# Attention, layer norm and an FP4 feed-forward block on eight cores: block clamps and a weight division move from VectorE to GpSimd

### Which function is being tuned?

```python
def attn(y):                     # y: (8, 2048, 256)
    q = (y @ Wq + bq) / sqrt(256); k = y @ Wk + bk; v = y @ Wv + bv
    w = softmax(causal(q @ k.T)); return (w @ v) @ Wo + bo

def fp4_quant_dequant(x):        # along the last dim, in blocks of 16
    scale = maximum(max(abs(xb)) / 6.0, 1e-12)
    xn = xb / scale              # snapped to 0, .5, 1, 1.5, 2, 3, 4, 6
    return snap(xn) * sign * scale

def fp4_linear(x, w): return einsum('bsk,nk->bsn', quant(x), quant(w))
def ffn(x): return fp4_linear(silu(fp4_linear(x, w_gate)) * fp4_linear(x, w_up), w_down)

x = layernorm(y + attn(y)); out = layernorm(x + ffn(x))   # w_gate, w_up: 704x256; w_down: 256x704
```

### What does the change do?

1. The two small clamps of SECOND and DOWN (`w_bounds`) go from VectorE to GpSimd; those of FIRST stay on VectorE. Their reciprocal now waits for GpSimd.
2. The division of FIRST and of SECOND goes from VectorE to GpSimd. The one of FIRST is the first big pass of GpSimd.
3. The block maxima of SECOND move on VectorE from slot 0 to the head, to the place where the division of FIRST stood; those of DOWN from slot 3 to slot 1, the reciprocal of DOWN from slot 4 to the end of slot 2.
4. The passes of GpSimd move together: FIRST divided, SECOND's clamps, FIRST added, the first residual pass, FIRST rounded and scaled; slot 1 the residual pass, DOWN's clamps, SECOND divided; slot 2 DOWN divided; slot 3 the residual pass, SECOND added, rounded and scaled; slot 5 the same for DOWN (before: added and rounded in slot 6, scaled in slot 7).
5. ScalarE's magnitude of SECOND moves from the end of slot 1 to slot 3, that of DOWN from slot 5 to slot 4, and in their slot both stand ahead of the wait for the row maximum and the exponentials. VectorE's magic clamps move from slot 2 to 3 (SECOND) and from slot 6 to 4 (DOWN).
6. For x, the clamp goes to GpSimd (`x_bounded`), where it stands behind h's division, and VectorE's reciprocal stands one slot later than before in the program: behind the first `rest_of_p` of the slot that divides the tile. VectorE keeps only the maxima at the end of the slot before.

```diff
-SECOND_MAX_SLOT, SECOND_INVERSE_SLOT, SECOND_DIVIDE_SLOT, SECOND_SIZE_SLOT, SECOND_ADD_SLOT, SECOND_SCALE_SLOT = 0, 0, 1, 1, 2, 3
-DOWN_MAX_SLOT, DOWN_INVERSE_SLOT, DOWN_DIVIDE_SLOT, DOWN_SIZE_SLOT, DOWN_ADD_SLOT, DOWN_SCALE_SLOT = 3, 4, 4, 5, 6, 7
+SECOND_INVERSE_SLOT, SECOND_DIVIDE_SLOT, SECOND_SIZE_SLOT, SECOND_ADD_SLOT = 0, 1, 3, 3
+DOWN_MAX_SLOT, DOWN_DIVIDE_SLOT, DOWN_SIZE_SLOT, DOWN_ADD_SLOT = 1, 2, 4, 5
...
+        def w_bounds(eng, n):
+            sixth = -SIXTH / NUDGE
+            eng.wait_ge(w_quant[n], W_MAX)
+            eng.tensor_scalar(wscale[:, n, :], winv[:, n, :], sixth, 6e-12 * sixth,
+                              ALU.mult, ALU.min).then_inc(w_quant[n], 1)
+            eng.wait_ge(w_quant[n], W_SCALE)
+            eng.tensor_scalar(winv[:, n, :], winv[:, n, :], SIXTH * NUDGE, 1e-12 * NUDGE,
+                              ALU.mult, ALU.max).then_inc(w_quant[n], 1)
...
                 if s == -1:
+                    w_divided(pool, FIRST)
+                    w_bounds(pool, SECOND)
                     w_added_magic(pool, FIRST)
+                    residual(0)
                     w_rounded_magic(pool, FIRST)
                     w_scaled(pool, FIRST)
...
+            def x_bounded(m):
+                wait(pool, x_max_set, after(m))
+                pool.tensor_scalar(xsize[:, m % 4, :], xsize[:, m % 4, :], SIXTH * NUDGE, 1e-12 * NUDGE,
+                                   ALU.mult, ALU.max).then_inc(x_size_set, 1)
...
                 if m4 is not None and m4 < LAST:
                     hv_divided(pool, m4)
                 for m in x_at_slot(s):
+                    x_bounded(m)
+                for m in x_at_slot(s):
                     xv_divided(pool, m)
...
-            residual(0)
             weights(-1)
...
                 copy_p(prev, 3)
+                if s == SECOND_SIZE_SLOT:
+                    size_of_w(SECOND)
+                if s == DOWN_SIZE_SLOT:
+                    size_of_w(DOWN)
                 if t is not None:
                     act.wait_ge(max_done, after(t))
...
             rest_of_work(*first_work[3], psB)
-            w_divided(dve, FIRST)
+            w_maxima(SECOND)
...
-                if s == DOWN_INVERSE_SLOT:
-                    w_inverse(DOWN)
-                if s == DOWN_ADD_SLOT:
+                if s == DOWN_SIZE_SLOT:
                     w_magics(dve, DOWN)
...
             def x_inverse(tile):
-                wait(dve, x_scale, after(tile, 3, 1))
-                wait(dve, xscale_set, after(tile - 4))
+                wait(dve, x_size_set, after(tile))
                 if tile >= 4:
                     wait(dve, *x_at(tile - 4, 1))
-                dve.tensor_scalar(xsize[:, tile % 4, :], xamax[:, :], SIXTH * NUDGE, 1e-12 * NUDGE,
-                                  ALU.mult, ALU.max).then_inc(x_scale, 1)
-                wait(dve, x_scale, after(tile, 3, 2))
-                dve.reciprocal(xinv[:, tile % 4, :], xsize[:, tile % 4, :]).then_inc(x_scale, 1)
+                dve.reciprocal(xinv[:, tile % 4, :], xsize[:, tile % 4, :]).then_inc(x_inv_set, 1)
...
                 rest_of_p(prev, 0)
+                for m in x_at_slot(s):
+                    x_inverse(m)
                 rest_of_p(prev, 1)
...
+                if s == DOWN_DIVIDE_SLOT:
+                    w_inverse(DOWN)
...
                 for m in x_at_slot(s + 1):
                     x_maxima(m)
-                    x_inverse(m)
```

More of the change, by code:

```diff
@@ L138, in program @@
         ve, rstd = sb("ve", [P, SLOTS, 2]), sb("rstd", [P, SLOTS, 2])
-        xamax = sb("xamax", [P, H // BLOCK])
         xinv, xsize = (sb(n, [P, 4, H // BLOCK]) for n in ("xinv", "xsize"))
@@ L212, in program @@
         ln1 = sem("ln1")
-        x_scale = sem("x_scale")
+        x_max_set = sem("x_max_set")
+        x_size_set = sem("x_size_set")
+        x_inv_set = sem("x_inv_set")
         h_scale = sem("h_scale")
@@ L421, in xv_divided @@
         def xv_divided(eng, m):
-            wait(eng, x_scale, after(m, 3))
+            wait(eng, x_inv_set, after(m))
             eng.tensor_tensor(blocks(xv[:, m % 2, :]), blocks(nx1[:, m % N_SLOTS, :]), spread(xinv[:, m % 4, :], H // BLOCK),
@@ L825, in step @@
                     copy_w(n)
-                if s == SECOND_SIZE_SLOT:
-                    size_of_w(SECOND)
-                if s == DOWN_SIZE_SLOT:
-                    size_of_w(DOWN)
                 for m in x_at_slot(s):
@@ L893, in w_inverse @@
             def w_inverse(n):
-                sixth = -SIXTH / NUDGE
-                dve.wait_ge(w_quant[n], W_MAX)
-                dve.tensor_scalar(wscale[:, n, :], winv[:, n, :], sixth, 6e-12 * sixth,
-                                  ALU.mult, ALU.min).then_inc(w_quant[n], 1)
-                dve.wait_ge(w_quant[n], W_SCALE)
-                dve.tensor_scalar(winv[:, n, :], winv[:, n, :], SIXTH * NUDGE, 1e-12 * NUDGE,
-                                  ALU.mult, ALU.max).then_inc(w_quant[n], 1)
                 dve.wait_ge(w_quant[n], W_DIV)
@@ L939, in _ @@
             w_maxima(FIRST)
+            w_bounds(dve, FIRST)
             w_inverse(FIRST)
@@ L951, in weights @@
             def weights(s):
-                if s == SECOND_MAX_SLOT:
-                    w_maxima(SECOND)
                 if s == SECOND_INVERSE_SLOT:
                     w_inverse(SECOND)
-                if s == SECOND_DIVIDE_SLOT:
-                    w_divided(dve, SECOND)
                 if s == SECOND_ADD_SLOT:
@@ L1056, in x_maxima @@
                 wait(dve, nx1_set, after(tile))
-                block_max(x_scale, nx1[:, tile % N_SLOTS, :], xamax[:, :])
+                wait(dve, xscale_set, after(tile - 4))
+                wait(dve, x_inv_set, after(tile - 4))
+                block_max(x_max_set, nx1[:, tile % N_SLOTS, :], xsize[:, tile % 4, :])
             def x_inverse(tile):
-                wait(dve, x_scale, after(tile, 3, 1))
-                wait(dve, xscale_set, after(tile - 4))
+                wait(dve, x_size_set, after(tile))
                 if tile >= 4:
                     wait(dve, *x_at(tile - 4, 1))
-                dve.tensor_scalar(xsize[:, tile % 4, :], xamax[:, :], SIXTH * NUDGE, 1e-12 * NUDGE,
-                                  ALU.mult, ALU.max).then_inc(x_scale, 1)
-                wait(dve, x_scale, after(tile, 3, 2))
-                dve.reciprocal(xinv[:, tile % 4, :], xsize[:, tile % 4, :]).then_inc(x_scale, 1)
+                dve.reciprocal(xinv[:, tile % 4, :], xsize[:, tile % 4, :]).then_inc(x_inv_set, 1)
             def maximum(t, prev, m4):
```

13 lines of the change are left out of this document (7 added, 6 removed).

### Where does the old version spend its time?

One profiled execution on the slowest core, in us unless ns is written; L12 is line 12 of the kernel. 1 busy time (PEld: TensorE's weight loads), 2 busy tenths in 40 slices (PEclk: granted clock), 3 DMA queues, 4 the chain that ended last, 5 costly groups with the idle time before them and its releaser, 6 DMA issues.

```text
span 307.2 us, 5146 instructions; the slowest of 8 cores (303.9 to 307.2 us)
## 1 busy us (share of the span) xinstructions
PE 274.8 (89%) x1873; PEld 257.5 (84%) x1873; DVE 239.7 (78%) x517; ACT 162.2 (53%) x344; POOL 145.9 (47%) x136
## 2 busy tenths in 40 slices
PE   4896499997697999799999999999799889999963
PEld 3785489896696979599998989989799889999952
DVE  0279989789669594968879697896839999998893
ACT  2244256561643667457293774838435545555443
POOL 3006958429704056564636456254536455444512
PEclk9799699999799999999999999999999999999999
DMA  4950010101000000000000000000000000000001
GB/s 121 269 201 0 0 34 5 34 2 34 0 2 0 2 11 0 0 3 9 2 9 3 3 23 2 26 2 3 25 2 26 19 17 19 17 17 20 18 34 53
DMA packets 9195, 8.20 MB, mean 27 GB/s; under 512 B 1553, under 2 KB 8914, under 8 KB 9170
## 3 DMA queue, kind: packets, MB, share of 16 engines
q1 hardware_dynamic: 8352, 7.87, 8.4%
q10 hardware_dynamic: 818, 0.00, 0.1%
HBM read 5.31 MB, written 2.10 MB: 24 GB/s over the span
## 4 chain that ended last, share of the span: by engine, by line
PE 57%; DVE 30%; ACT 4%; issue 4%; DMA 2%; POOL 1%; DVEq 0%; SPq 0%; ACTq 0%; POOLq 0%
PE psS L1203 9%; PE psS L1204 9%; PE psS L1207 9%; PE psO L1203 6%; PE psO L1207 6%; PE psO L1204 6%; DMA probs<-in_L_attn_Wk 2%; DVE xsize L1064 2%; PE psA L1341 2%; DVE hamax L994 2%; ACT probs L818 2%; DVE ffn L1038 2%; DVE chunk_max L1085 2%; PE psA L1390 2%; DVE pT_lo L973 2%
## 5 line engine op out<-in xcount | busy, mean ns | idle before, releaser
L1203 PE MATMUL psO<-v_hi,pT_hi 128*128 128x256 f32 x136 | 39.6, 291 | 1.8 <-DVE pT_lo L973 1.6
L818 ACT ACTIVATE probs<-psS,exp_bias 128x128 f32<-128x128 f32 (+15 forms) x16 | 18.7, 1170 | 38.9 <-DVE exp_bias L1097 38.8
L1207 PE MATMUL psO<-v_hi,pT_lo 128*128 128x256 f32 x136 | 38.6, 284 | 0.0
L1204 PE MATMUL psO<-v_lo,pT_hi 128*128 128x256 f32 x136 | 38.5, 283 | 0.0
L1203 PE MATMUL psS<-wgu_hi,xT_hi 128*128 128x352 f32 x96 | 31.9, 332 | 1.6 <-DVE xT_lo L984 1.6
L438 POOL TENSOR_TENSOR xq<-xq,xscale 128x256 f32<-128x256 f32 x16 | 10.2, 638 | 46.6 <-DVE xq L432 46.6
L501 POOL TENSOR_TENSOR hq<-ffn,hscale 128x704 f32<-128x704 f32 x15 | 20.9, 1395 | 23.7 <-DVE ffn L483 22.8
L1203 PE MATMUL psS<-yT_hi,qT_hi 128*128 128x512 f32 (+3 forms) x80 | 31.3, 391 | 0.0
L1204 PE MATMUL psS<-wgu_lo,xT_hi 128*128 128x352 f32 x96 | 31.0, 323 | 0.0
L1207 PE MATMUL psS<-wgu_hi,xT_lo 128*128 128x352 f32 x96 | 31.0, 323 | 0.0
L1207 PE MATMUL psS<-yT_hi,qT_lo 128*128 128x512 f32 (+3 forms) x80 | 29.2, 365 | 0.0
(11 more groups left out here) (218 smaller groups left out, 894.8 us busy)
## 6 DMA issues: line engine op xcount, KB each, us to landing
y_in<-in_L_attn_y_all SPq DMA_DIRECT2D x8, 256.0 KB, 7.7
out<-x SPq DMA_DIRECT2D x16, 128.0 KB, 1.7
hq<-in_L_ffn_w_down SPq DMA_DIRECT2D x1, 704.0 KB, 9.8
ffn<-in_L_ffn_w_gate SPq DMA_DIRECT2D x1, 640.0 KB, 6.7
ffn<-in_L_ffn_w_up SPq DMA_DIRECT2D x1, 640.0 KB, 9.3
hT_x<-hT SPq DMA_DIRECT2D x12, 32.0 KB, 1.8
probs<-in_L_attn_Wq SPq DMA_DIRECT2D x1, 256.0 KB, 3.0
probs<-in_L_attn_Wk SPq DMA_DIRECT2D x1, 256.0 KB, 7.5
```

The source lines that it names most:

```text
L818: act.activation(probs[:, t % 2, 0:(t + 1) * P], psS[:, moved(t):moved(t) + (t + 1) * P], ACT.Exp, bias=exp_bias[:, t % 2:t % 2 + 1], accu ...
L1203: pe.matmul(dst, a_hi, b_hi, start=first, stop=False)
L1204: pe.matmul(dst, a_hi, b_lo, start=False, stop=False)
L1207: return pe.matmul(dst, a_lo, b_hi, start=False, stop=last)
```

### How fast was the old version?

| what | us |
|---|---|
| runs, median of 3 | 311.35 (309.18 to 323.46) |
| the profiled execution's own time | 308.98 |
| its span on the slowest core (core 7) | 307.2 |
| spans of the 8 cores | 303.9 to 307.2 |
| VectorE busy | 239.7 (78%) |
| TensorE busy, weight loads apart | 274.8 (89%) |
| ScalarE busy | 162.2 (53%) |
| GpSimd busy | 145.9 (47%) |

### Faster or slower?

Run time went down by 3.3%.

The changed kernel takes 302.71 us (median of 4 runs, 299.53 to 323.19), the kernel before 311.49 us beside it (309.18 to 323.46). The ratio is 0.967, 95% interval 0.960 to 0.974; ratios compare undisturbed executions alone (of this set 299.53 and 301.97 us for the changed kernel), while the medians beside them are of all. A second set of runs gave 300.14 against 309.69 us, 0.968 (0.961 to 0.975). The profiled execution took 299.53 us with a span of 297.7 us, 9.45 us less than the one shown of before. The forecast was 301.0 us, a gain of 8.0 us.

A forecast was written before the change was run, and what follows sets the result against it. TensorE held 57% of the span and VectorE 30%, whose savings count only where TensorE waits for it. Terms summed to 8.1 us, less 0.1 for round trips: 8.0 off 308.98 gives 301.0 us, range 298.5 to 305.5.

The forecast's parts named there:

- slot 17: Reciprocal of x at the slot's start still waits behind h's division, now for x_bounded: 0 gained.
- Head and slot 0: Magic clamp of FIRST ends 0.78 us earlier, maxima and clamps leave; VectorE 6.1 us ahead, TensorE's 5.39 us idleness goes.
- GpSimd's row: GpSimd's passes from 25.95 us, clamps 0.25 each; slot 4's rounding at 48.5 blocks VectorE's magic clamp, leaving 1.3 us lead.
- Slots 6 to 8: No GpSimd pass meets x's first clamp in slots 6 and 7, 2.6 us; TensorE's clock in slot 8, 0.5.
- Slots 9, 10 and 15: At these slots' ends x's clamp and reciprocal no longer delay the lo tile: 0.6, 1.7 and 1.4 us.
- Slots 11 to 14: TensorE has no gap there, so nothing is gained: 0.
- One sign: First reciprocals of x were to have no idle time before them except in slot 17.
- A: Slot 4: VectorE's magic clamp comes before GpSimd's rounding; lead 3.4 instead of 1.3 us, 298.9 us; chance 0.12.
- B: TensorE, without a gap from 44 to 54 us, may lose its clock; neither 1.3 nor 0.5 arrives, 302.8; chance 0.2.
- C: Slots 3 and 4: GpSimd's next pass goes before VectorE's magic clamp; gain 2.1 us, 306.9 us; chance 0.09.
- D: VectorE waits for GpSimd's clamp of x as before, in slots 10, 11, 16; last three terms go, 304.7; chance 0.11.
- E: GpSimd's twelve large passes up to SECOND's scaling each stretch by 1.37 us; unit 2 16.5 us later, 317.5; chance 0.04.

The follow-up runs named there:

- e1: The kernel before with only x's part changed: clamp on GpSimd, reciprocal one slot later; weight passes as before. 305.47 us, 0.989 to the kernel before.
- e6: The changed kernel with x's clamp back on VectorE, at the new place together with the reciprocal. 301.26 us, 0.973 to the kernel before.
- e8: The kernel before with x's clamp still on VectorE, moved with its reciprocal behind the slot's first rest_of_p. 306.22 us, 0.987 to the kernel before.
- e2: The changed kernel with x's clamp and reciprocal back on VectorE at the slot's end, weights' part kept. 306.21 us, 0.990 to the kernel before.
- e4: The changed kernel with ScalarE's magnitudes behind the exponentials, magic clamps at the end of slots 3 and 4, unit 2 last in slot 5. 298.28 us, 0.962.
- e3: The changed kernel with the magic clamps of SECOND and DOWN on one column of 1408. 300.40 us, 0.971 to the kernel before.
- e5: The changed kernel with x's clamp on GpSimd but the reciprocal right behind the maxima, a slot earlier. 310.45 us, 1.003 to the kernel before.

### Why was the prediction right, and where not?

The terms, as the marks give them for after (the slot 8 term as the two executions have it). Slots 10 to 14 are counted on TensorE, at the first product of gate and up of a slot, since VectorE's mark of slot 11 comes 0.45 us late in every kernel that clamps x on GpSimd at the new place. The first line is no term of the sum, and the 0.1 us for round trips has no measurement of its own:

```
term                              predicted   measured
head, at slot 1                      6.1        6.1
lead left at slot 5                  1.3        0.8
slots 6 and 7                        2.6        3.0
slot 8, clock                        0.5        0.5 and -0.2
end of slot 9                        0.6        0.7
end of slot 10                       1.7        1.9
slots 11 to 14                       0          0.7
end of slot 15                       1.4        1.4
slot 17                              0          0.1
round trips                         -0.1        -
sum                                  8.0        9.0 and 8.4
```

**Head and slot 0.** Right: 0.79 us from the shorter magic clamp, 5.3 us from the maxima and clamps that left, no `c` or `winv` clamp on VectorE after 20 us (core 1).

**GpSimd's row, and by it the lead left behind slot 4, is the step that was mis-sized.** The mechanism was the predicted one: the clamp meets the rounding, is blocked to its end, gets in ahead of the scaling. Forecast were some 3.8 us, measured 3.62. What was off is when GpSimd's row gets there. Core 1's first magic clamp starts at 25.11, the one on which the forecast counted at 25.07, so the clocks can be laid side by side. The second residual pass ended at 37.74 (forecast 37.5), the division of SECOND began at 39.02 (38.0): DOWN's two clamps with their gaps took 1.3 us, not 0.5. They had been priced near VectorE's smallest, 0.25 us, and take 0.51 us each. The other 0.2 us the row had from its start, 26.19 instead of 25.95. The rounding began at 49.30 instead of 48.5, `yT_lo` at 53.19 instead of 52.5, and the lead came out 0.5 us smaller in the table, 0.7 on core 1. All of that loss was there before the clamp of slot 4 (2.81 us of lead against the 3.55 forecast); slot 4 itself then took 2.0 us where the forecast had 2.25.

**Slots 6 to 8.** Right in mechanism, and within 0.4 us. The waits in TensorE at 75.00 and 80.65, 1.62 and 2.88 us, became one of 1.96 us on core 1 (0.55 on core 4), and from 81 to 84 us the clock was 1.00 instead of 0.50. e1, where such waits stood again, had 0.83 over 72 to 92 us on five of its eight cores, before 0.91 on seven, after 0.91 or 1.00. What the clock alone is worth isn't separated: the step from slot 7 to slot 9 was +0.45 us in one execution of the changed kernel and -0.2 in the other; the first lies within the 0 to 1.1 given for it, the second just below.

**Slots 9, 10 and 15** came within 0.2 us. **Slots 11 to 14** were taken at nothing, for want of a gap in TensorE; they gave 0.7 us in after, e1, e6 and e8 alike, and nothing in e2 (-0.1). So they are the x part's. The first product of gate and up starts earlier by 0.1, 0.2 and 0.35 us in slots 12, 13 and 14, steps too small to stand as idle time; what makes them was not taken apart. This was the largest miss, and it hid the other: the sum came within 0.4 to 1.0 us with terms off by -0.5 and +0.7. That part is luck. One sign failed as well: a second reciprocal of x had idle time before it, 0.27 us in slot 16 beside the 1.20 us of slot 17.

**The base.** From the profiled executions the gain is 9.45 us, from the medians 8.8, in the second set 9.5, and the ratio of 0.967 amounts to 10.3 of 311.49; the forecast was 8.0. Its 301.0 was made against 308.98 and so lies 1.7 below the median of 302.71, whose base was 311.49.

**Rivals.** A, the caught change of passes with 3.4 us at slot 5, did not happen: the clamp took 3.62 us. e4 and e3, with 3.1 and 3.3 us there, show what the end would have had of it, 0.4 to 2.7 us by the executions compared. B, that TensorE eats the lead, did not happen either: it had 1.5 us of idleness from 44 to 54 us at clock 1.00, and in e3 the lead of slot 4 stayed when VectorE alone had less to do. C, that GpSimd's next pass goes first, did not: VectorE came first in both slots, and the pass behind it grew by 0.5 to 0.6 us. The Trainium skill's "SBUF — State Buffer", section "Who interferes with whom", has it that whichever is issued first holds the ports for its whole instruction; with VectorE's clamp issued at 49.65 and the pass at 52.60 the trace agrees. I had priced the opposite reading, that the queue's next pass counts as issued. D is absent in after, but real once the reciprocal doesn't move (e5). E did not happen: no pass over 128x1408 took more than 3.25 us.

### What carries over to other kernels?

Before an instruction that a neighbour blocks is given to that neighbour, try it a few instructions later on its own engine: here that was worth all of the late slots' gain, and giving it away without moving its reader cost 2.9 us against leaving it alone (e5 against e2) and used up the gain of the weights (1.003). Where a long row of one engine and a short instruction of another meet, the question is where in a pass the short one arrives: 0.35 us after its start the magic clamp took 3.62 us, 0.37 us before its end 1.12 us. So every small instruction ahead of it in the row wants its true price. And compare kernels from a mark behind the loads, core by core: up to slot 7 the leads repeated to 0.05 us, where the starts of the cores scatter by 4. The median core of several executions is a second such measure, and here it told apart kernels that the slowest core did not.
